# A graph attention kernel: single-row fetches from SyncE, constants off GpSimd, and an early softmax for settled tiles

**Profile.** The page is one execution under the profiler, slowest core; times in us unless marked ns, Lnnn a source line. Parts: engine busy times, 40 slices in busy tenths (PEclk is TensorE's granted clock), DMA queues, the critical chain, the costliest instruction groups (busy, mean ns, idle before and its releaser), DMA issues.

```text
span 4104.7 us, 57779 instructions
## 1 busy us (share of the span) xinstructions
PE 3006.3 (73%) x10447; PEld 1471.5 (36%) x10448; DVE 1418.9 (35%) x3449; ACT 769.4 (19%) x1309; POOL 3068.1 (75%) x3245
## 2 busy tenths in 40 slices
PE   6977777777777777777776777777777777677765
PEld 4533333333333333333333333333333333333332
DVE  5444444444444444444432222222222222222222
ACT  4321111111111111111111111111111111111111
POOL 6777777777777777777777777777777777777774
PEclk9999898898889898898899898898888998988897
DMA  7544444444444444444443433343333333334332
GB/s 211 141 130 117 118 117 122 119 118 117 123 118 117 119 123 118 118 117 124 118 114 105 108 106 104 104 110 104 104 105 109 105 104 106 107 106 105 105 109 55
DMA packets 304958, 469.85 MB, mean 114 GB/s; under 512 B 80801, under 2 KB 146465, under 8 KB 304498
## 3 DMA queue, kind: packets, MB, share of 16 engines
q1 hardware_dynamic: 200082, 255.00, 21.5%
q0 software_dynamic: 103328, 211.82, 19.8%
q10 hardware_dynamic: 1216, 0.14, 0.0%
HBM read 446.81 MB, written 19.86 MB: 114 GB/s over the span
## 4 chain that ended last, share of the span: by engine, by line
POOL 66%; issue 21%; PE 6%; DMA 5%; POOLq 1%; DVE 0%; ACT 0%; SPq 0%; DVEq 0%
POOL rows L490 66%; DMA rows<-pq_dram,src_i 4%; PE banks L710 1%; PE banks L753 1%; PE banks L725 1%; DMA xa<-in_x_chunks_dram 1%; PE banks L762 1%; PE banks L676 1%; POOLq L523 0%; PE banks L740 0%; POOLq L524 0%; PE banks L718 0%; PE banks L734 0%; ACT hidden L596 0%; DMA xa<-in_x_rows_dram,seg_col 0%
## 5 line engine op out<-in xcount | busy, mean ns | idle before, releaser
L490 POOL DMA_INDIRECT rows<-pq_dram,src_i x3160 | 2993.5, 947 | 963.1 <-issue 945.4
L967 DVE SCALAR_TENSOR_TENSOR hidden<-banks,bias_col,sloped 128x512 f32<-128x512 f32 x806 | 605.0, 751 | 2350.6 <-ACT sloped L630 1252.6
L725 PE MATMUL banks<-ident,rows 128*128 128x128 f32 x3160 | 555.8, 303 | 1008.1 <-DMA rows<-pq_dram,src_i 1007.1
L630 ACT ACTIVATE sloped<-banks,bias_col 128x512 f32<-128x512 f32 x806 | 553.7, 687 | 3217.7 <-PE banks L725 3173.3
L710 PE MATMUL banks<-hidden,a_wide 128*128 128x512 f32 x1612 | 975.4, 691 | 11.7 <-DVE hidden L967 11.4
L753 PE MATMUL banks<-edge,w_fold 128*128 128x512 f32 x1612 | 945.7, 672 | 0.0
L725 PEld LDWEIGHTS banks<-ident,rows 128*128 128x128 f32 x3160 | 386.5, 152 | 1322.2 <-DMA rows<-pq_dram,src_i 1265.8
L762 PE MATMUL banks<-onehot,pk 128*128 128x512 bf16 x2418 | 689.0, 396 | 0.0
L762 PEld LDWEIGHTS banks<-onehot,pk 128*128 x2418 | 252.5, 104 | 653.9 <-issue 569.4
L753 PEld LDWEIGHTS banks<-edge,w_fold 128*128 128x128 f32 x1612 | 326.1, 220 | 273.8 <-issue 273.8
L950 DVE TENSOR_SCALAR onehot<-dst_b,iota_f 128x512 bf16<-128x512 uint16 x806 | 294.2, 365 | 4.3 <-issue 2.3
(11 more groups left out here) (138 smaller groups left out, 693.7 us busy)
## 6 DMA issues: line engine op xcount, KB each, us to landing
dst_b<-in_dst_pairs_dram SPq DMA_DIRECT2D x403, 256.0 KB, 3.8
edge<-in_edges_dram SPq DMA_DIRECT2D x403, 256.0 KB
rows<-pq_dram,src_i POOLq DMA_INDIRECT x3160
xa<-in_x_chunks_dram SPq DMA_DIRECT2D x25, 256.0 KB, 4.2
pq_dram<-hidden SPq DMA_DIRECT2D x25, 256.0 KB, 3.6
node_x<-in_x_blocks_dram SPq DMA_DIRECT2D x100, 64.0 KB
node_r<-in_x_rows_dram SPq DMA_DIRECT2D x100, 64.0 KB
y_dram<-node_y SPq DMA_DIRECT2D x100, 64.0 KB
```

Of the source, the lines that this page charges most:

```text
L490: pool.indirect_dma_start(to, None, source, bass.IndirectOffsetOnAxis(at, 0)).then_inc(s, 16)
L630: act.activation(sloped[:, h, :], pre[2 * slot + h], ACT.Identity, bias=bias_col[:, 1:2], scale=SLOPE).then_inc(s_sloped, 1)
L725: last = pe.matmul(pre[2 * slot + h][:, k * P:(k + 1) * P], rows[:, 2 * u + h, k, :], ident[:, :], is_transpose=True, start=False, stop=(k ...
L967: dve.scalar_tensor_tensor(out=hidden[:, j, :], in0=pre[j], scalar=bias_col[:, 0:1], in1=sloped[:, h, :], op0=ALU.add, op1=ALU.max).then_i ...
```

**Old kernel.**

| | before |
|---|---|
| time, median of 3 runs | 4106.18 us (4105.81 to 4108.26) |
| the profiled execution's own time | 4106.68 us |
| its span in the profile | 4104.7 us |
| busy: TensorE (PE) | 3006.3 us, 73% |
| busy: GpSimd (POOL) | 3068.1 us, 75% |
| busy: VectorE (DVE), ScalarE (ACT) | 1418.9 us and 769.4 us |
| chain of waits, by engine | POOL 66%, issue 21%, PE 6%, DMA 5% |
| HBM | 114 GB/s over the span |

**Computes.**

```python
h = x @ Wn + bn                                    # x: 12500 x 128, all f32
attn_in = concatenate([(x@Wq+bq)[src], (x@Wk+bk)[dst], edge_attr_64@We+be], -1)   # 412500 edges, dst sorted
hmid = leaky_relu(attn_in @ A1 + b1, 0.2)
scores = leaky_relu(hmid @ A2 + b2, 0.2)           # 8 heads
w = softmax(scores.mean(-1), axis=0)               # over all edges
out = segment_sum(w[:, None] * (x@Wv+bv)[dst], src, num_segments=12500)
y = h + out
result = layernorm(x + gamma * layernorm(y) + beta)
```

**Change tried.**

- In turns 27 to 49 (counted from 0), GpSimd gathers 63 tiles a turn; the last tile of the last group of each turn is fetched by SyncE, one transfer of 512 bytes for each of its 128 rows, with the row's number loaded from DRAM into a register. These are spread over the pairs of a turn by `SP_ROWS`. TensorE waits for them beside the gathers.
- The last group gathers three tiles in place of four.
- GpSimd's iota, memset and affine_select are gone. VectorE makes these constants with memset, a scan and compares, with one matmul that turns the row of numbers; the first loads are in another order.
- The maximum of the settled tiles (those up to the last two quads) is reduced over the partitions as soon as it is known; their exponentials are taken against it in four parts beside the last group, with their flags; behind the true maximum only the last tiles' exponentials are left, and one factor scales the settled ones. The loop's first step of the segment key is taken ahead of it.

```diff
+QUARTERS = 4
-EARLY_FIRST = 8
+SP_ROWS = 0, 16, 20, 20, 20, 20, 20, 12
@@ sync
-            sp.dma_start(w_in[:, 0, :], wqT).then_inc(s_first, 16)
-            sp.dma_start(a1_in[:, :, :], A1.rearrange("(c p) n -> p c n", p=P)).then_inc(s_first, 16)
             src_load(0, 0)
+            sp.dma_start(a1_in[:, :, :], A1.rearrange("(c p) n -> p c n", p=P)).then_inc(s_first, 16)
...
+            def single_rows(i, u):
+                if u == 1:
+                    sp.wait_ge(s_added, RING * i)
+                    sp.sem_inc(s_passed, 1)
+                n, first = SP_ROWS[u], sum(SP_ROWS[:u])
+                index = [sp.alloc_register(f"row{next(names)}") for _ in range(n)]
+                sp.load(index, src_tiles[bass.ds(RING * TILES * (i + 1) - 1, 1), first:first + n])
+                for k, r in enumerate(index):
+                    row = bass.RuntimeValue.of_register_unchecked(r, min_val=0, max_val=n_pad - 1)
+                    sp.dma_start(rows[first + k:first + k + 1, RING - 1, TILES - 1, :],
+                                 pq_dram[bass.ds(row, 1), :]).then_inc(s_row_of[u], 16)
...
+                    if late and SP_ROWS[u]:
+                        single_rows(i, u)
@@ gpsimd
-            pool.iota(iota_i[:, :], [[P, P]], base=0, channel_multiplier=1).then_inc(s_iota, 1)
-            pool.iota(row_i[:, :], [[1, P]], base=0, channel_multiplier=0).then_inc(s_iota, 1)
-            pool.memset(ones_f[:, :], 1.0).then_inc(s_const, 1)
...
-            def turn(i, w, later, of=RING):
+            def turn(i, w, later, of=RING, late=False):
...
-                    for k in range(TILES):
+                    for k in range(TILES - (late and r == RING - 1)):
...
+            pool.wait_ge(s_max_part, 1)
+            pool.partition_all_reduce(cols[:, 16:17], score[:, tiles:tiles + 1], P, RED.max).then_inc(s_max, 1)
@@ scalar
+            act.wait_ge(s_near, 1)
+            for n in range(QUARTERS // 2):
+                exp_near(n)
             heads_slope(quads - 1, (quads - 1) % 2)
+            for n in range(QUARTERS // 2, QUARTERS):
+                exp_near(n)
             act.wait_ge(s_soft, 3)
-            for n, (a, b) in enumerate(halves):
-                act.activation(score[:, a:b], score[:, a:b], ACT.Exp, bias=cols[:, 2:3], scale=1.0 / H,
-                               accum_out=cols[:, 13 + n:14 + n]).then_inc(s_exp, 1)
+            act.activation(score[:, settled:tiles], score[:, settled:tiles], ACT.Exp, bias=cols[:, 2:3], scale=1.0 / H,
+                           accum_out=cols[:, 22:23]).then_inc(s_exp, 1)
+            act.activation(cols[:, 23:24], cols[:, 16:17], ACT.Exp, bias=cols[:, 2:3], scale=1.0 / H).then_inc(s_exp, 1)
+            act.wait_ge(s_exp, 2)
+            act.wait_ge(s_flags, QUARTERS)
+            act.activation(score[:, 0:settled], score[:, 0:settled], ACT.Copy, scale=cols[:, 23:24]).then_inc(s_scaled, 1)
@@ tensor
+            pe.matmul(col_ps, row_f[0:1, :], ones_f[0:1, :], start=True, stop=True).then_inc(s_col, 1)
...
+                elif late and 2 * u + h == RING - 1:
+                    pe.wait_ge(s_rows[2 * u + h], 48 * (i + 1) + 16 * late_turn)
+                    for v, n in enumerate(SP_ROWS):
+                        if n:
+                            pe.wait_ge(s_row_of[v], 16 * n * (i - late_turn + 1))
@@ vector
+            dve.tensor_tensor_scan(row_f[:, :], ones_f[:, :], ident[:, :], -1.0, ALU.add, ALU.add).then_inc(s_const, 1)
...
+            dve.tensor_tensor(ident[:, :], row_f[:, :], col_ps, ALU.is_equal).then_inc(s_const, 1)
+            dve.tensor_tensor(before[:, :], row_f[:, :], col_ps, ALU.is_lt).then_inc(s_const, 1)
...
+            def flags_near(n):
+                a, b = parts[n]
+                dve.wait_ge(s_exp_near, n + 1)
+                dve.tensor_scalar(nonzero[:, a:b], score[:, a:b], 0.0, None, ALU.not_equal).then_inc(s_flags, 1)
```

More of the change, by code:

```diff
@@ L21 @@
+import itertools
 from contextlib import ExitStack
@@ L74, in over_pairs, with iteration @@
     assert turns > with_nodes + 1 and full > peel
-    def iteration(i, nodes):
+    def iteration(i, nodes, late=False):
         for u in range(TURN_PAIRS):
-            pair_step(u + TURN_PAIRS * i, u % 2, u // 2 + halves * i, u, i)
+            pair_step(u + TURN_PAIRS * i, u % 2, u // 2 + halves * i, u, i, late)
             if nodes:
@@ L88, in over_pairs @@
     with eng.Fori(with_nodes, turns) as i:
-        iteration(i, False)
+        iteration(i, False, True)
     for u in range(LAST_PAIRS):
-        pair_step(u + TURN_PAIRS * turns, u % 2, u // 2 + halves * turns, u, turns)
+        pair_step(u + TURN_PAIRS * turns, u % 2, u // 2 + halves * turns, u, turns, True)
 def wait(eng, sem, value):
@@ L152, in build @@
         bias_col = sb("bias_col", [P, 2], F32)
-        iota_i = sb("iota_i", [P, P], I32)
         iota_f = sb("iota_f", [P, P], F32)
-        row_i = sb("row_i", [P, P], I32)
+        row_f = sb("row_f", [P, P], F32)
         ident = sb("ident", [P, P], F32)
@@ L172, in build @@
         score = sb("score", [P, tiles + 1], F32)
-        cols = sb("cols", [P, 16], F32)
+        cols = sb("cols", [P, 24], F32)
         key = sb("key", [P, key_cols], F32)
@@ L220, in build @@
         fold_ps, bias_ps = banks[:, 6, :], banks[:, 7, 0:1]
+        col_ps = banks[:, 7, P:2 * P]
         s_weights = sem("weights_loaded")
@@ L230, in build @@
         s_folded = sem("folded_copied")
-        s_iota = sem("iota_made")
+        s_col = sem("column_numbers_made")
         s_zeros = sem("zeros_made")
@@ L254, in build @@
         s_rows = [sem(f"rows_gathered{i}") for i in range(RING)]
+        s_row_of = [sem(f"single_rows_fetched{u}") for u in range(TURN_PAIRS)]
         s_added = sem("rows_added")
@@ L274, in build @@
         s_max = sem("maximum_ready")
+        s_near = sem("settled_bias_ready")
+        s_exp_near = sem("settled_exponentials_ready")
+        s_flags = sem("settled_flags_ready")
+        s_near_sum = sem("settled_sum_ready")
         s_exp = sem("exponentials_ready")
+        s_scaled = sem("settled_exponentials_scaled")
         s_total = sem("total_ready")
@@ L345, in row_of @@
             eng.dma_start(t[:, :], b.rearrange("(a n) -> a n", a=1).to_broadcast([P, b.shape[0]])).then_inc(s, 16)
+        last_tiles = [k for k in range(TILES) if n_edges > (TILES * (groups - 1) + k) * P]
         SPAN_STEPS = 2 * info_cols + 5
-        halves = (0, tiles // 2), (tiles // 2, tiles)
-        MADE = 7
+        settled = min(n_edges // P, QUAD * TILES * (quads - 2))
+        used = -(-n_edges // P)
+        parts = [(settled * n // QUARTERS, settled * (n + 1) // QUARTERS) for n in range(QUARTERS)]
+        assert settled >= QUARTERS and settled < used <= tiles
+        MADE = 8
+        threes = turns // SRC_RING
+        late_threes = -(-(blocks + BLOCK_LAG + TURN_PAIRS // 2) // (TURN_PAIRS // 2 * SRC_RING))
+        late_turn = SRC_RING * late_threes
+        assert sum(SP_ROWS) == P and 1 - (-(blocks + BLOCK_LAG) // (TURN_PAIRS // 2)) == late_turn
         def pq_stored(eng):
@@ L433, in node_step, with turn @@
                                  node_o[:, :]).then_inc(s_node_out, 16)
-            def turn(i, w, nodes):
+            names = itertools.count()
+            def single_rows(i, u):
[9 more added lines that the diff above has]
+                                 pq_dram[bass.ds(row, 1), :]).then_inc(s_row_of[u], 16)
+                for r in index:
+                    sp.free_register(r)
+            def turn(i, w, nodes, late=False):
                 for u in range(TURN_PAIRS):
@@ L444, in turn @@
                         src_load(i + SRC_RING - 1, (w + SRC_RING - 1) % SRC_RING)
+                    if late and SP_ROWS[u]:
+                        single_rows(i, u)
             def three_turns(j, nodes):
                 for w in range(SRC_RING):
-                    turn(SRC_RING * j + w, w, nodes)
-            threes = turns // SRC_RING
+                    turn(SRC_RING * j + w, w, nodes, not nodes)
             halves_of_three = TURN_PAIRS // 2 * SRC_RING
@@ L453, in _ @@
             full = (blocks + TURN_PAIRS // 2) // halves_of_three
+            pq_stored(sp)
             for w in range(SRC_RING):
@@ L462, in _ @@
             for w in range(turns - SRC_RING * threes):
-                turn(SRC_RING * threes + w, w, False)
+                turn(SRC_RING * threes + w, w, False, True)
             for u in range(LAST_PAIRS):
@@ L499, in _ @@
             pool.wait_ge(s_src[0], 16)
-            for r in range(EARLY_FIRST):
+            for r in range(RING):
                 early(r)
-            pool.iota(iota_i[:, :], [[P, P]], base=0, channel_multiplier=1).then_inc(s_iota, 1)
-            pool.iota(row_i[:, :], [[1, P]], base=0, channel_multiplier=0).then_inc(s_iota, 1)
-            pool.memset(ones_f[:, :], 1.0).then_inc(s_const, 1)
[L506 to L518, removed]
-            def turn(i, w, later, of=RING):
```

(137 more changed lines are left out.)

**Estimate beforehand.** GpSimd's gathers were taken to bound nearly the whole kernel: 4106.2 - 9 - 28.7 - 1.2 - 4 = 4063 us, with a little less gain taken, so 4067 us, range 4055 to 4110 us.

**Outcome.** The kernel now needs 6.9% more time.

The kernel became slower: 4389.15 us (4387.17 to 4396.24, 8 runs) against 4104.77 us, a ratio of 1.0695 (95% interval 1.0684 to 1.0707), 284 us more. The forecast was 4067 us.

A forecast was written before the change was run, and what follows sets the result against it.

The forecast's parts named there:

- GpSimd bounds the kernel at 1.25 us a tile of gathered rows: Nearly the whole kernel: each 128-row gather costs GpSimd 947 ns plus 0.30 us idle, while TensorE waits for rows.
- About 9 us from taking the constants off GpSimd: Kernel start: GpSimd's 10.15 us standstill and constants go; its first product-table gather then waits for TensorE, so about 9 us.
- About 4 us from the early softmax: Tail, from the exponentials' start to the end of the counting matmuls: of 7.4 us, some 4 us come off.
- 1.2 us from the last group's fourth tile: Last group: three tiles gathered in place of four, 1.2 us more saved.
- 28.7 us from 23 gathers moved to SyncE: 28th to 50th turn: one tile of 64 goes to SyncE, saving 28.7 us only if SyncE keeps up.
- some 16 us of a turn: SyncE's turn: of 78.6 us, after 54 for rows and 8.3 for pair loads, about 16 remain for seven index loads.
- The ring absorbs a late load: Late turns: the ring of sixteen groups absorbs a late load, but not a SyncE turn longer than GpSimd's.
- The strongest way to a slower kernel: Late turns: rows at 0.52 us, index loads at 2 us make SyncE's turn 89 us, ending near 4310; slower overall: 0.16.

**Why the prediction was wrong.**

The main cause of the 284 us: from the 28th turn on (a turn is 64 tiles, eight pairs of groups), SyncE's serial work in a turn (the loads of eight pairs, 128 transfers of single rows, and seven loads of their row numbers into registers) takes 93.9 us on average, where GpSimd's 64 gathers took 80 us. SyncE issues the edges' loads itself, between the others, so they come late, and TensorE waits 655.6 us for them. 23 turns x 13.9 us = 320 us; 300 us of them are lost, as some 20 are absorbed once, and the rest of the change wins 15 us back: without the single rows the kernel took 4087.65 us, against 4389.15 with them.

- **GpSimd bounds the kernel at 1.25 us a tile of gathered rows.** Right before the change, and right again in each run in which SyncE kept up: with the registers loaded only once, the kernel took 4058.9 us.
- **About 9 us from taking the constants off GpSimd.** Nearly right: the first gather from the product table began 10.3 us earlier (92.5 against 102.8 us), and did wait for TensorE's first group.
- **About 4 us from the early softmax, 1.2 us from the last group's fourth tile, which is no longer gathered.** Nearly right: the stretch behind the last gathered rows, where the softmax lies, fell by 5.5 us, from 43.1 to 37.6. The fourth tile lies ahead of that stretch. Without the single rows the kernel took 4087.65 against 4102.94 us, so start and end together gave 15.3 us where 14.2 were forecast.
- **28.7 us from 23 gathers moved to SyncE.** This is the term that failed. It was taken in full on the assumption that seven loads of row numbers fit into some 16 us of a turn, 2.3 us each, though no row of the trace before priced one from DRAM. (SyncE's register loads there, L469 and L473, fetch one number from on-chip memory, in 0.46 and 0.28 us.) The gain itself was sized right: with the registers loaded only once, so that SyncE kept up, the kernel took 28.7 us less than without the single rows. Right in this step: 0.41 us a row (0.42 was estimated) and 8 to 9 us for the loads of eight pairs. Wrong: a load is two blocking reads one after the other, the tensor's pointer for 1.38 us and then the numbers from DRAM for 1.5 to 2.4 us, about 4.3 us in all, so 30 us a turn. In place of 28.7 us less came 300 us more.
- **The ring absorbs a late load, but not a SyncE whose turn is longer than GpSimd's.** Right. SyncE waited less than 10 us in all in 1956 us of the kernel after. With all seven loads kept but one row behind each the kernel took 4058.3 us; with all 128 transfers kept but no loads in a turn, 4058.9 us; with 112 rows, 4185.3 us; with four loads of 32 numbers in place of seven, 4249.1 us. Either part alone fits into the 78.6 us of GpSimd's 63 gathers, and a us cut from the sum of a turn returns in each of the 23 turns. The run without loads also spared 11 us of address work a turn; by the sum SyncE would keep up with it too, which was not run.
- **The strongest way to a slower kernel: SyncE needs 89 us a turn, and the time ends near 4310 us.** This was what happened, with other shares: a cheaper row (0.41, not 0.52 us), a dearer load (4.3, not 2 us), 93.9 us a turn on average. A slower kernel was given a chance of 0.16. The slack was 16 us a turn and the unpriced term had to stay under 2.3 us a piece, while the quickest transfer of 0.5 KB from DRAM in the profile before took 2.0 us to land (to `seg_col`), 14 us for seven; an even chance would have been the honest one. The upper end of 4110 us then had no ground: each us over the limit costs 23 us.

The Trainium skill, "DMA: Bandwidth & Descriptors", section "Latency and other measured facts", puts the floor of a `tensor_load` at about 600 ns. The traces are consistent with it, as the shortest single read in these loads took 1001 ns. By that floor alone an estimate for two reads is 1.2 us, and the measured pairs of reads, 1.38 + 2.32 us, took three times as much.

The granted clock of TensorE in the stretch from 3000 to 3900 us was 0.80 of full speed after and 0.88 before, between its two levels of 1.2 and 2.4 GHz. The lower one goes with TensorE's waits for edges. It isn't the cause: TensorE has 6% of the chain in both kernels.

**What to carry to other kernels.**

Work moved from the bounding engine to an idle-looking one has to fit into that engine's serial time per loop turn, its waits and blocking reads among it; write that sum down, and if one term has no measured row, take its price from a similar thing in the trace, and widen the range by what twice that price would cost over all turns. An engine without busy time in a profile, such as SyncE, is not free: look at the spacing of its instructions, not at their durations. When the sum is over the limit and neither part is alone, either lever helps, fewer items or fewer blocking loads; kernels with one part taken away at a time show whether that is so.

**What the runs showed of the hardware.**

- Loading registers from a DRAM tensor on SyncE cost two blocking reads a call. The pointer took 1.38 us in the kernel after (median, up to 2.57) and 1.79 with four loads of 32 numbers, the numbers 1.92 us for 16 and 3.59 us for 32, so (3.59 - 1.92) / 16 = 0.10 us a number. The Trainium skill, "Runtime: NRT & Kernel Launch", section "Instruction fetch mechanics", gives about 200 ns a register for bulk loads; here a further number took about half of that, and the measurement decides.
- Issuing a 512-byte transfer with a register address costs SyncE 0.41 us, of which the DMA instruction itself is 0.23 us; without the address operation it is 0.32 us.
- 2944 such transfers of single rows beside GpSimd's gathers did not slow the gathers: 947 ns each in the kernel before, 946 in the kernel after, and 947 with the registers loaded once.
